# Attention matmuls as 64-row halves, scores step by step, mask from 64-row constants

## The diff under test

Every long matmul of the attention stage (Q, K, V and W projections, value products) is split along its contraction into two matmuls of 64 rows. One works on rows 0 to 63 of the array ("lane" 0), the other on rows 64 to 127 (lane 1), and both add into the same bank. The planner puts them out in rounds: one half for each lane, in different banks. When a bank is next written from the other lane, TensorE waits for the semaphore of the earlier matmul ("turn", or "pv"). Up to two projections are open at a time. Scores are planned one step at a time. The mask comes from 64-row constants, two column halves of 64 for each head. The ones matrix moves to a reused place. The planner's durations and delays are changed, Q and K are due 25 steps ahead instead of 12, and the second half of V earlier. The feed-forward matmuls and the short units stay as they were.

```diff
-LAG = 120.0
+LAG = {"ACT": 250.0, "DVE": 290.0, "POOL": 215.0, "SP": 0.0}
+MM = 222.0
+SWITCH = 110.0
+APART = 250.0
+MIXED = 0.5
+QD = 25
...
 NS = {
-    "qk_evict": 700, "rope_cos": 700, "rope": 550, "n_reduce": 1100, "n_bound": 800, "v_evict": 700,
...
+    "qk_evict": 610, "rope_cos": 600, "rope": 500, "n_reduce": 1400, "n_bound": 950, "v_evict": 610,
...
-                due = first_step(P, b) - 12 if P != 7 else 6 * PER + 7 + 6 * b
+                due = first_step(P, b) - QD if P != 7 else 6 * PER + 7 + 6 * b
...
+    def round(self, x, y):
+
+        self.to_mode(64)
+        lens, ops = [0, 0], []
+        for lane, o in ((0, x), (1, y)):
+            if o is not None:
+                ops.append(self.put(lane, o[2]))
+                lens[lane] += o[1]
...
+        self.emit("round", tuple(ops))
+        ends = [self.t + c * MM / 512 for c in lens]
...
+    def best_pair(self, lanes, t):
+        best = None
...
+                if not ops or len(ops) == 2 and where(x) == where(y):
+                    continue
+                kinds = [o[2][0] for o in ops]
+                value = sum(o[1] for o in ops) / max(o[1] for o in ops)
+                value += MIXED * (len(set(kinds)) == 2) + CROWD * crowded * kinds.count("P")
+                value -= NEWPEN * sum(len(o[2]) == 3 and o[2][0] == "F" for o in ops)
...
-                for n in (ev[1], ev[1] + 1):
-                    if banded:
-                        for eh in range(2):
-                            o = (n % 2) * 1024 + eh * 512 + (STEPS[n][2] - 4 * Ts) * 128
-                            mm = e.matmul(psS[:, o:o + 128], ident, maskt, start=False, stop=True)
-                        mm.then_inc(SEM["score"], 1)
...
+                for q in range(2 if banded else 0):
                     for eh in range(2):
                         r = slice(64 * eh, 64 * eh + 64)
...
+                        o = (n % 2) * 1024 + eh * 512 + c0 + 64 * q
+                        mm = e.matmul(psS[:, o:o + 64], maskt[r, 128 * q:128 * q + 128],
+                                      maskt[r, 256:320], start=False, stop=(q == 1))
+                mm.then_inc(SEM["score"], 1)
+            elif what == "round":
+                for at in after.get(no, ()):
+                    if at in turns:
+                        e.wait_ge(SEM["turn"], turns[at])
+                    else:
+                        e.wait_ge(SEM["pv"], pv_signal[at[0]][2])
...
+                for j, op in enumerate(ev[1]):
+                    r = slice(64 * op[0], 64 * op[0] + 64)
+                    if op[1] == "P":
...
+                        mm = e.matmul(psP[:, eh * 512 + c0:(eh + 1) * 512], vt[r, :],
+                                      pt[n % NPT][r, eh * 512 + c0:(eh + 1) * 512],
+                                      start=not begun, stop=(halves_g[(g, eh)] == 8 * Ts + 8))
...
+                    else:
+                        u, i = op[2], op[3]
+                        lhs, rhs = long_operands(u, i)
+                        mm = e.matmul(bank(u), lhs[r, :], rhs[r, :], start=(halves_f[u] == 0),
+                                      stop=(halves_f[u] == 15))
```

More of the change, by code:

```diff
@@ L74, in __init__ @@
         self.t, self.mode = 0.0, 128
-        self.long, self.i_mm = None, 0
+        self.open = []
+        self.halves = {}
+        self.wrote = {}
+        self.p_done = {}
         self.bank_unit, self.bank_of = [None, None], {}
@@ L178, in begin_at @@
             P, b = u[1], u[2]
-            i = len(self.qk)
+            i = len(self.qk) + sum(x[0] in "QK" for x in self.open)
             need = [("x_load", P // 8, b), ("wqk_load", P)]
             if P >= 2:
-                need.append(("scores", last_step(P - 2, 3) - 1))
+                need.append(("scores", last_step(P - 2, 3)))
             if i >= 5:
@@ L188, in begin_at @@
             if s == 1:
[L189 removed]
+                need.append(("pv", last_step(4 * h + 3, 3)))
         elif k == "N":
@@ L196, in begin_at @@
         elif k == "Z":
-            need = [("w2_sum", NFC - 1)]
+            need = [("w2_sum", NFC - 1), ("ones_f",)]
         elif k == "W":
@@ L233, in fill_choice @@
                 if at is not None:
[L234 to L240, removed]
-        return min(found) if found else None
+                    found.append((max(self.t, at, bk[1]), 1, u))
@@ new lines, in short_choice, with next_long, apart @@
+        return min(found) if found else None
+    def next_long(self):
+        found = []
+        for rank, queue in ((2, self.qk_queue), (2, self.v_queue), (3, self.late)):
+            if queue and (rank < 3 or self.n_pv < NST):
+                at = self.begin_at(queue[0][2])
+                if at is not None:
+                    found.append((max(self.t, at), rank, queue[0][0], queue[0][2]))
+        return min(found) if found else None
+    def apart(self, bank, lane, t):
+        last = self.wrote.get(bank)
+        return t if last is None or last[0] == lane else max(t, last[1] + APART)
@@ new lines, in half_ops @@
+    def half_ops(self, lane):
+        ended, out = self.ended, []
+        for n in range(self.n_pv, min(self.n_pv + 2, self.n_score)):
+            P, Ts, k = STEPS[n]
+            at = ended.get(("exp", n))
+            if at is None or k == 0 and n > self.n_pv:
+                break
+            if P % 4 == 0 and k >= 4 * Ts:
+                v = ended.get(("v_evict", ("V", P // 8, P // 4 % 2, k)))
+                if v is None:
+                    break
+                at = max(at, v)
+            g = P * NBLK + Ts
+            if g and k == 0:
+                x, y = ended.get(("num", g - 1)), ended.get(("den", g - 1))
+                if x is None or y is None:
+                    break
+                at = max(at, x, y - 600)
+            done = self.p_done.setdefault(n, set())
+            for eh in range(2):
+                if (lane, eh) in done:
+                    continue
+                if n > self.n_pv and STEPS[self.n_pv][2] == 0 and not {(0, eh), (1, eh)} & self.p_done[self.n_pv]:
+                    continue
+                out.append((self.apart(("pv", eh), lane, max(self.t, at)), step_cols(n), ("P", n, eh)))
+        longs = 0
+        for u in self.open:
+            if self.halves[u][lane] < 8 - (u != self.open[0] and self.halves[self.open[0]][lane] < 8):
+                out.append((self.apart(("fill", self.bank_of[u]), lane, self.t), 512, ("F", u)))
+                longs += 1
+        if len(self.open) < 2:
+            new, bk = self.next_long(), self.bank_at()
+            if new is not None and bk is not None:
+                out.append((max(new[0], bk[1]), 512, ("F", new[3]) if not longs else ("F", new[3], "new")))
+        return out
@@ new lines, in round_choice @@
+    def round_choice(self):
+        lanes = [self.half_ops(0), self.half_ops(1)]
+        both = [x[0] for ops in lanes for x in ops]
+        if not both:
+            return None
+        t = min(both)
+        best = self.best_pair(lanes, t)
+        if best[0][0] > -1.3:
+            later = self.best_pair(lanes, t + LOOK)
+            if later[0][0] < -1.6:
+                best = later
+                t = max(o[0] for o in best[1:] if o is not None)
+        return t, best[1], best[2]
+    def best_pair(self, lanes, t):
+        best = None
+        crowded = self.n_score - self.n_pv >= NPT
+        where = lambda o: ("pv", o[2][2]) if o[2][0] == "P" else o[2][1]
+        for x in [None] + [o for o in lanes[0] if o[0] <= t + 30]:
+            for y in [None] + [o for o in lanes[1] if o[0] <= t + 30]:
+                ops = [o for o in (x, y) if o is not None]
+                if not ops or len(ops) == 2 and where(x) == where(y):
+                    continue
+                kinds = [o[2][0] for o in ops]
+                value = sum(o[1] for o in ops) / max(o[1] for o in ops)
+                value += MIXED * (len(set(kinds)) == 2) + CROWD * crowded * kinds.count("P")
+                value -= NEWPEN * sum(len(o[2]) == 3 and o[2][0] == "F" for o in ops)
+                value -= 0.02 * sum(o[2][0] == "P" and o[2][1] > self.n_pv for o in ops)
+                key = (-value, [repr(o[2]) for o in ops])
+                if best is None or key < best[0]:
+                    best = key, x, y
+        return best
@@ L249, in pe_choice @@
             P, Ts, k = STEPS[n]
[L250 to L266, removed]
+            need = [("rope", ("Q", P, Ts)), ("rope", ("K", P, Ts))] if k == 0 else []
+            if n >= 2:
+                need.append(("exp", n - 2))
+            if all(x in ended for x in need):
+                found.append((max([self.t] + [ended[x] for x in need]), 0, "scores"))
+        f = self.short_choice()
         if f is not None:
-            found.append((f[0], 2, f[3]))
+            found.append(f)
+        r = self.round_choice()
+        if r is not None:
+            found.append((r[0], 2, r[1:]))
         return min(found, key=lambda x: x[:2]) if found else None
```

(136 more changed lines are left out.)

201 lines of the change are left out of this document (111 added, 90 removed).

## What the kernel has to compute

```python
# x: (16, 2048, 1024); 16 heads of 64; FF = 4096
def attn(x, Wq, Wk, Wv, Wo):
    Q, K, V = split_heads(x @ Wq.T), split_heads(x @ Wk.T), split_heads(x @ Wv.T)
    Q, K = rope(Q), rope(K)
    logits = Q @ K.T / sqrt(64)
    logits = where(causal, logits, -inf)
    return merge_heads(softmax(logits) @ V) @ Wo.T

def ffn(x, w1, b1, w2, b2):              # w1: (4096, 1024), w2: (1024, 4096)
    h = gelu(x @ binarize(w1).T + b1)    # binarize(w) = mean|row| * sign(w)
    return h @ binarize(w2).T + b2

x = layernorm(x + attn(x, Wq, Wk, Wv, Wo))
x = layernorm(x + ffn(x, w1, b1, w2, b2))
```

## The kernel as it stood

| | |
|---|---|
| measured, median of 3 | 2123.14 us (2121.14 to 2162.69) |
| profiled execution, its own time | 2125.27 us |
| span of its slowest core (all cores) | 2123.7 us (2105.3 to 2123.7) |
| TensorE matmul busy | 1937.5 us, 91%, 9732 matmuls |
| ScalarE / VectorE / GpSimd busy | 978.7 (46%) / 944.1 (44%) / 716.3 us (34%) |
| chain that ended last | PE 72%, issue 10%, ACT 8%, DVE 5% |
| score matmuls (L985), 64 rows | 1280, 214.0 us busy, 367 ns mean |
| value matmuls (L1009) | 1280, 305.5 us busy, 362 ns mean |
| projections Q, K (L923) | 1024, 273.7 us busy, 394 ns mean |
| granted TensorE clock of the slowest core | 0.969 |

### Profiler output for the unedited kernel

How to read it: one execution, slowest core, us unless ns; L and a number is a source line. 1 busy time by engine, 2 the same in 40 slices (tenths; PEclk the granted TensorE clock), 3 DMA queues, 4 the chain that set the end, 5 groups by cost and what they waited for, 6 DMA issues and landing times.

```text
span 2123.7 us, 33082 instructions; the slowest of 8 cores (2105.3 to 2123.7 us)
## 1 busy us (share of the span) xinstructions
PE 1937.5 (91%) x9732; PEld 830.3 (39%) x9732; DVE 944.1 (44%) x1444; ACT 978.7 (46%) x1154; POOL 716.3 (34%) x725
## 2 busy tenths in 40 slices
PE   4888888888988888888879999999999999999998
PEld 1333333333333333333334444444444444444443
DVE  3367755776457655575433241332323233231303
ACT  1467884787857778578773113031221303112130
POOL 2345534565357655575432021121102112021000
PEclk9999999999999999999999999999999999999999
DMA  8232222335332323531332121221212122120201
GB/s 137 59 86 67 85 69 68 94 81 128 104 90 83 92 73 86 151 81 33 126 109 84 66 100 60 80 100 50 90 53 106 61 80 70 48 82 20 80 1 60
DMA packets 86555, 169.52 MB, mean 80 GB/s; under 512 B 14448, under 2 KB 55664, under 8 KB 84720
## 3 DMA queue, kind: packets, MB, share of 16 engines
q1 hardware_dynamic: 79904, 144.32, 20.6%
q0 software_dynamic: 6480, 23.07, 6.5%
HBM read 127.49 MB, written 46.14 MB: 82 GB/s over the span
## 4 chain that ended last, share of the span: by engine, by line
PE 72%; issue 10%; ACT 8%; DVE 5%; DMA 2%; SPq 1%; POOL 1%; ACTq 0%; DVEq 0%; POOLq 0%
PE psS L1026 21%; PE psP L1051 18%; PE psP L1009 7%; ACT AR L1073 7%; PE psS L985 6%; PE psF L923 5%; PE psF L960 5%; PE psF L931 4%; PE psF L1051 3%; PE psS L994 2%; DVE AR L1197 1%; DMA AR<-AR 1%; SPq L716 1%; ACT AR L1084 1%; ACT AR L1082 1%
## 5 line engine op out<-in xcount | busy, mean ns | idle before, releaser
L1073 ACT ACTIVATE AR<-psS,cols 128x1024 bf16<-128x1024 f32 (+3 forms) x640 | 598.4, 982 | 272.3 <-PE psS L985 132.9
L1112 ACT ACTIVATE AR<-psS,b1s,a 128x512 bf16<-128x512 f32 x256 | 199.1, 778 | 739.1 <-PE psS L1026 739.1
L1026 PE MATMUL psS<-AR 128*128 128x512 bf16 x2048 | 460.8, 380 | 1.3 <-DVE AR L1279 1.3
L1051 PE MATMUL psP<-AR 128*128 128x512 fp8e4 x1792 | 391.3, 379 | 0.2 <-DVE AR L1287 0.2
L923 PE MATMUL psF<-AR 128*128 128x512 bf16 x1024 | 273.7, 394 | 45.0 <-DMA AR<-wkp 19.0
L1009 PE MATMUL psP<-AR 128*128 128x512 bf16 (+3 forms) x1280 | 305.5, 362 | 0.6 <-issue 0.2
L1026 PEld LDWEIGHTS psS<-AR 128*128 128x128 fp8e4 x2048 | 198.5, 98 | 231.9 <-issue 4.9
L985 PE MATMUL psS<-AR 64*128 64x512 bf16 (+3 forms) x1280 | 214.0, 367 | 67.5 <-ACT AR L1073 56.2
L1051 PEld LDWEIGHTS psP<-AR 128*128 128x128 bf16 x1792 | 174.5, 98 | 212.4 <-issue 5.4
L897 POOL TENSOR_SCALAR AR<-AR 128x1 f32<-128x1 f32 x32 | 7.1, 221 | 613.0 <-DVE AR L1305 613.0
L1287 DVE TENSOR_TENSOR AR<-psP,AR 128x1024 f32<-128x1024 f32 x28 | 34.3, 1224 | 367.6 <-PE psP L1051 367.6
(11 more groups left out here) (71 smaller groups left out, 1579.4 us busy)
## 6 DMA issues: line engine op xcount, KB each, us to landing
AR<-AR SPq DMA_DIRECT2D x512, 32.0 KB, 1.9
AR<-w1p SPq DMA_DIRECT2D x32, 512.0 KB, 3.7
AR<-w2p SPq DMA_DIRECT2D x32, 512.0 KB, 4.0
AR<-xs SPq DMA_DIRECT2D x32, 512.0 KB, 3.9
x_d<-AR SPq DMA_DIRECT2D x32, 512.0 KB, 2.6
AR<-x_d SPq DMA_DIRECT2D x32, 512.0 KB, 3.3
y<-AR SPq DMA_DIRECT2D x32, 512.0 KB, 2.7
AR<-xp POOLq DMA_DIRECT2D x8, 1024.0 KB, 11.3
```

What stands on the lines that cost most here:

```text
L1026: mm = e.matmul(psS[:, (fc % 4) * 512:(fc % 4 + 1) * 512], bw1[:, dc, fc * 128:(fc + 1) * 128], src[:, :, dc, :], start=(dc == 0), stop=(d ...
L1051: mm = e.matmul(ps[:, hf * 512:(hf + 1) * 512], h_fm[c][:, j * 128:(j + 1) * 128], bw2[c // 8][:, c % 8, hf * 512:(hf + 1) * 512], start=( ...
L1073: e.activation(pt[n % NPT].rearrange("p (e q) -> p e q", q=512)[:, :, c0:512], psS[:, o:o + 1024].rearrange("p (e q) -> p e q", q=512)[:, ...
L1112: e.activation(h_fm[fc], psS[:, (fc % 4) * 512:(fc % 4 + 1) * 512], AF.Gelu, bias=b1s[:, fc:fc + 1], scale=a1[:, fc:fc + 1]).then_inc(SEM[ ...
```

## On the chip

Run time went up by 11.9%.

The changed kernel takes 2372.01 us (median of 4), the kernel before 2122.14 us: a ratio of 1.1185, 95% interval 1.1165 to 1.1204. It is 250 us slower. (Executions disturbed on one die are left out of every ratio; for the run with the new mask alone, two of four, at 2,242 and 2,255 us, so its two others are given one by one.)

The account below looks back on a forecast made before the run. The prediction took TensorE to set the pace in attention (72% of the chain of waits), with savings there moving the end equally. Its terms, -50 -5 -15 -40 +15 +20 = -75, gave 2,048 us, range 1,990 to 2,110.

Parts of the forecast that it names:

- the term of what the change adds: Attention's long matmuls: twice the instructions, a few ns each on some 3,000 long pairs, adding 15 us.
- A second term: Attention's rounds: only one half occupied, unequal widths on the diagonal, waits when a bank changes row half, adding 20 us.
- That two halves side by side keep the throughput of one whole matmul: Attention's long matmuls: 64-row matmuls on different row halves run side by side, so splitting keeps throughput.
- Switches of the array's form: Around score matmuls: each pair of score steps pays about 0.16 us; 320 pairs, about 50 us saved.
- The mask in halves of 64 rows: Masks of diagonal pairs: 0.23 us falls to about 0.11 on 128 pairs, saving 15 us.
- The waits for exponentials and for the bound: TensorE in attention waits 53 us for exponentials, 37 us for the bound; finer choice should recover about 40 us.
- 50 + 5 + 40 = 95 us: Attention savings: 50 us score-step switches, 5 us the bound matmuls' own switches, 40 us waits for exponentials and bound.
- The strongest way to the other side: Attention's rounds: halves lack a partner or waits drain the array; 110 us lost, about 2,158 us; slower by over 2%: 0.10.
- -15 + 15 + 20 = 20: Attention terms: mask halves save 15 us, doubled instructions add 15 us, half-occupied or unequal rounds and row-half waits add 20 us.

Follow-up runs that it names:

- a plan with 460 waits fewer: Changed kernel with each wait once, planner's bonus for rounds mixing projection and value product turned from 0.5 to -0.5 (880 one-half rounds): 2136.84 us, ratio 1.0075.
- the plans with other look-ahead: Changed kernel with each wait once, planner's look-ahead for fuller rounds from 100 ns to 0 (908 one-half rounds): 2139.87 us; to 250 (560): 2188.76 us.

## Review

### Why the prediction was wrong

**The cause.** Forecast were 75 us of gain; measured were 250 us of loss. The loss is TensorE's instruction queue, held up by semaphore waits. The changed program waits anew for every half of every value product, and again for numerators, denominators and the order of the row halves: 6,954 waits in attention against 2,475. Each takes at least 0.105 us of the queue, also where its value was reached long ago, and a round of two halves has only 0.215 us of matmul to hide them behind. With nothing changed but that TensorE waits once for each value (4,040 waits fewer) the kernel takes 2,156.8 us instead of 2,372.0: 215 of the 250 us, 86%. The other way round, 4,096 satisfied waits put into the old kernel cost it 52 us. That kernel then had 6,571 waits in attention, nearly as many as the changed one, so the number of waits alone does not make 215 us. It counts what stands around them: in the changed kernel twice as many long matmuls, each of half the rows, and 1,798 waits for TensorE's own earlier halves. Which of these makes each wait dearer was not tried.

**The step that failed** is the term of what the change adds: "twice the instructions, a few ns each on some 3,000 long pairs, 15 us". It had no row behind its few ns. It priced matmuls and weight loads and left the waits between them at nothing, though the change puts waits ahead of each round, and seven in a row took 0.74 us of the queue in one place. The trace of the kernel before would have shown what they take: its waits are separate instructions in the queue too, no two of them closer than 0.105 us.

**A second term was too small:** 20 us for rounds with only one half occupied, unequal widths and waits when a bank changes its row half. The plan's rounds come to 1,585,280 columns where full pairs would need 1,376,256; at 0.215 us for 512 that is 88 us. By the starts and widths in the traces, an estimate, TensorE streams in attention for 743 us before and for 833 us after the change with each wait once, for 212 of them on one row half alone.

**That two halves side by side keep the throughput of one whole matmul: right.** Rounds of a projection half and a value half, both 512 columns wide, follow each other after 0.21 us once the waits are out of the way.

**Switches of the array's form, forecast at 0.16 us for each pair of score steps and 50 us in all: right where it can be seen.** With each wait once, scores start 0.216 us (median) after a full 64-row round, and a full round 0.220 us after scores. In the old kernel the same steps take 0.312 and 0.324 us, about 0.1 us more each. What that sums to over the kernel was not measured by itself. The Trainium skill, TensorEngine Tiling (Array Packing), "Key Properties", says that a change of the tiling mode drains the engine; the pause of about 0.1 us in the old kernel agrees with it.

**The mask in halves of 64 rows, forecast to save 15 us: right.** Alone in the old kernel, with the ones matrix moved too, it gave 17 us, 2,104.0 and 2,105.2 us against 2,121.5.

**The waits for exponentials and for the bound, 40 of 90 us to be recovered: these did shrink, but that alone proves no saving.** In the changed kernel the scores' wait for exponentials fell from 53.4 to 8.3 us and the wait for the bound from 37.0 to 3.1 us. Value and projection halves wait another 17.1 and 8.2 us for exponentials, and idle time ahead of some instructions is no saving if the queue is late as well. The fairer test is the kernel with each wait once: 12.6 and 6.7 us. All that was to be saved in switches and waits, 50 + 5 + 40 = 95 us, can be set beside the time of attention in which nothing streams or the clock is low: 373 us before and 309 there, 64 us less.

**The strongest way to the other side** was forecast as rounds with one half only, or waits between row halves that drain the array: if a sixth of 3,000 rounds lost 0.22 us each, 110 us and 2,158 us. The plan has 766 rounds with one half of 3,184, a quarter, and their columns are the 88 us above. With each wait once the kernel is at 2,156.8 us, but that it meets the 2,158 so closely is in part luck, as the savings and the losses both differ from the forecast. Fewer such rounds did not make it faster: with one planner constant changed, 908 took 2,139.9 us, 560 took 2,188.8, and 880 took 2,136.8, where 766 took 2,156.8. From 766 to 560 the streaming time fell by 20 us, but 43 us more passed with nothing streaming or at the lower clock. None of this reaches the 2,372 us that were measured; the redundant waits do.

**The clock is a follower here.** Attention's granted clock fell from 0.95 to 0.90, which as lost time is, by estimate, about 0.10 x 1,361 - 0.05 x 1,116 = 80 us of the 250. But with the redundant waits alone taken out it was at 0.94 again, so those 80 us are mostly part of the 215 and no second cause.

**What stays open.** With each wait once the kernel is still 36 us slower than before, and 109 us above the forecast. Against the forecast, by the same estimate, 70 us are streaming time, which grew by 90 us where -15 + 15 + 20 = 20 were forecast, and 31 are the smaller saving, 64 for 95. What the waits that are left cost is not known: they are 2,914, over a thousand of them for the changes of row half; a plan with 460 waits fewer gained 20 us, at the price per wait found before (0.053 us would give 25), but the plans with other look-ahead moved by 17 and 32 us with only some 75 waits of difference. What a change of row half costs beyond its wait was not settled, nor why a redundant wait cost 0.053 us in the changed kernel and an added one 0.013 us in the old.

### What to carry to other kernels

Count the waits on the busiest engine as instructions, in the trace and in the diff: here each took 0.105 us of TensorE's queue although the profile counts none of it as busy. Splitting work into pieces multiplies them, so a generator of programs should remember the highest value waited for on each semaphore and leave out the rest; that alone was 215 us here. Count the columns of half-filled rounds in the plan as well: they were 88 us here, where 20 were forecast for them and two smaller things. And test a restructuring with that in place before blaming its schedule.

### What the runs showed of the hardware that was not expected

Semaphore waits on TensorE that stand next to each other are 0.105 to 0.107 us apart at the full and at the lower clock alike (2,384 of 2,785 pairs and 404 of 493 in the changed kernel, seven in a row from 608.35 to 608.99 us among them), though each is shown as 51 ns. Up to a limit they hide: 4,096 of them in the old kernel cost 0.013 us each.

The two row halves do not keep step. In the changed kernel the plan has four projection halves alone, all on rows 0 to 63, and then rounds with a value half on rows 0 to 63 and the first halves of the next projection on rows 64 to 127:

```profile
53.91 1.93 PE L1192 MATMUL psF<-AR 64*128 64x512 bf16 x6
55.62 0.52 PE L1184 MATMUL psP<-AR 64*128 64x384 bf16 x1
```

Six halves started before that value half, not four, at 53.911, 54.338, 54.764, 54.804, 55.191 and 55.206 us: the two extra ones belong to the other row half, and started as soon as the queue had them, one of them ahead of a matmul that stands before it in the program (55.191 us). A round with one half in the plan is thus not always one in time. Over the whole of attention this evens out little: with 560, 766 and 908 such rounds in the plan, one row half streamed alone for 171, 212 and 232 us. The Trainium skill, TensorEngine Tiling (Array Packing), "Key Properties", has tiles operate independently; the trace agrees. The Trainium skill, TensorE: Matmul & The Clock Gate, "The mechanism" of its Part 3, has matmuls start and end strictly in program order; these starts differ, and the measurement decides.
